# Twenty idle products at the head, memsets and setup work moved behind first score tiles, own tiles for the second piece's splits, and a new order of steps

**Profile.** How to read it: one execution, slowest core, us unless ns; L and a number is a source line. 1 busy time by engine, 2 the same in 40 slices (tenths; PEclk the granted TensorE clock), 3 DMA queues, 4 the chain that set the end, 5 groups by cost and what they waited for, 6 DMA issues and landing times.

```text
span 564.2 us, 12618 instructions
## 1 busy us (share of the span) xinstructions
PE 508.7 (90%) x3951; PEld 240.3 (43%) x4006; DVE 462.8 (82%) x847; ACT 445.3 (79%) x935; POOL 331.4 (59%) x688
## 2 busy tenths in 40 slices
PE   2377999979999999999999999999999999999984
PEld 1153435343444435453445435453445444543342
DVE  5788998987887998879887998879887999799423
ACT  1443988887978889888888889889888888888971
POOL 4372595455944586477755586478756556464650
PEclk9895999997999999999999999999999999999999
DMA  5485054010620153120720153110710104000000
GB/s 186 117 259 152 22 172 116 10 44 3 221 75 3 44 168 87 44 63 5 228 65 21 44 169 86 44 63 11 234 56 22 44 19 111 2 22 1 3 20 37
DMA packets 41298, 43.67 MB, mean 77 GB/s; under 512 B 2064, under 2 KB 39440, under 8 KB 41232
## 3 DMA queue, kind: packets, MB, share of 16 engines
q1 hardware_dynamic: 40944, 42.34, 24.8%
q10 hardware_dynamic: 288, 0.53, 0.3%
HBM read 21.50 MB, written 20.97 MB: 75 GB/s over the span
## 4 chain that ended last, share of the span: by engine, by line
PE 62%; DVE 17%; issue 8%; ACT 7%; POOL 5%; DMA 1%; ACTq 0%; DVEq 0%; another core or an unknown queue 0%; POOLq 0%
PE pv_ps L841 19%; PE s_ps L805 16%; PE st_ps L819 16%; DVE tops L1031 7%; PE mix_ps L733 5%; ACT probs L681 4%; DVE tops L1040 3%; PE mix_ps L747 1%; POOL diag L1152 1%; DVE xn L936 1%; PE mix_ps L778 1%; DVE scaled L1064 1%; POOL probs L1194 1%; PE mix_ps L784 1%; ACT sums_t L689 1%
## 5 line engine op out<-in xcount | busy, mean ns | idle before, releaser
L681 ACT ACTIVATE probs<-st_ps 128x512 f32<-128x512 f32 (+2 forms) x624 | 320.8, 577 | 55.9 <-PE st_ps L819 37.7
L1031 DVE TENSOR_REDUCE tops<-s_ps 128x1 f32<-128x512 f32 (+4 forms) x496 | 292.2, 631 | 47.0 <-PE s_ps L805 45.1
L805 PE MATMUL s_ps<-k_op,q_op 96*128 96x128 bf16 (+3 forms) x1152 | 218.5, 279 | 22.5 <-DVE tops L1031 10.0
L819 PE MATMUL st_ps<-q_op,k_op 128*128 128x512 bf16 (+3 forms) x713 | 201.9, 326 | 3.8 <-issue 1.5
L1194 POOL TENSOR_SCALAR_AFFINE_SELECT probs<-probs 128x128 f32<-128x128 f32 (+2 forms) x368 | 130.6, 369 | 126.4 <-ACT probs L681 116.7
L841 PE MATMUL pv_ps<-probs,v_op 128*32 128x512 f32 (+3 forms) x1536 | 156.4, 499 | 0.4 <-ACT probs L681 0.4
L805 PEld LDWEIGHTS s_ps<-k_op,q_op 96*128 96x128 bf16 x1152 | 93.9, 99 | 83.7 <-DVE tops L1031 25.9
L819 PEld LDWEIGHTS st_ps<-q_op,k_op 128*128 128x128 bf16 x768 | 67.8, 98 | 123.6 <-ACT probs L681 82.9
L1040 DVE TENSOR_REDUCE tops<-diag 128x8 f32<-128x1024 f32 x64 | 77.6, 1213 | 12.9 <-POOL diag L1152 12.8
L652 ACT ACTIVATE diag<-s_ps 128x512 f32<-128x512 f32 x128 | 79.4, 620 | 9.4 <-PE s_ps L805 9.4
L1152 POOL TENSOR_SCALAR_AFFINE_SELECT diag<-diag 128x1024 f32<-128x1024 f32 x64 | 70.3, 1099 | 5.5 <-ACT diag L652 5.1
(11 more groups left out here) (111 smaller groups left out, 410.1 us busy)
## 6 DMA issues: line engine op xcount, KB each, us to landing
split_dram<-qk_p SPq DMA_DIRECT2D x36, 384.0 KB, 3.4
q_op<-split_dram SPq DMA_DIRECT2D x32, 288.0 KB
k_op<-split_dram SPq DMA_DIRECT2D x32, 288.0 KB
out<-y SPq DMA_DIRECT2D x8, 256.0 KB, 2.0
split_dram<-qk_p SPq DMA_DIRECT2D x6, 288.0 KB, 4.0
split_dram<-probs SPq DMA_DIRECT2D x6, 288.0 KB, 3.9
x_all<-x SPq DMA_DIRECT2D x3, 512.0 KB, 6.9
split_dram<-qk_p SPq DMA_DIRECT2D x6, 96.0 KB, 2.1
```

Of the source, the lines that this page charges most:

```text
L681: act.activation(probs[:, buffer(n, t, RING, NAU), 0:w], st_ps[:, buffer(n, t, STBANKS, NAU), 0:w], ACT.Exp, scale=SCALE)\
L805: mm = pe.matmul(s_ps[:, buffer(n, t, SBANKS, NSU), c * w:(c + 1) * w], q_op[0:MROW, t % OPS, h, P * i:P * (i + 1)], k_op[0:MROW, t % OPS, ...
L819: mm = pe.matmul(st_ps[:, buffer(n, t, STBANKS, NAU), c * nq:(c + 1) * nq], k_op[:, t % OPS, h, P * kb:P * (kb + 1)], q_op[:, t % OPS, h, ...
L1031: dve.tensor_reduce(tops[:, half, i % 4, heads[0]:heads[-1] + 1, slot], s_ps[:, buffer(n, t, SBANKS, NSU), 0:len(heads) * nk * P].rearrang ...
```

**Timings so far.**

| what | value |
|---|---|
| median of three runs | 566.7 us (565.84 to 567.51) |
| the profiled execution's own time | 565.91 us |
| its span in the profile | 564.2 us |
| TensorE (matmul) busy | 508.7 us, 90% |
| VectorE busy | 462.8 us, 82% |
| ScalarE busy | 445.3 us, 79% |
| GpSimd busy | 331.4 us, 59% |
| mean granted TensorE clock | 0.975 of full |

**Task.**

```python
xn = layernorm(x)                                    # no affine, eps 1e-5
xh = xn.reshape(4, 1024, 16, 8).transpose(0, 2, 1, 3)
q, k, v = split(xh @ Wqkv + bqkv, 3)                 # the same 8x24 weight for all 16 heads
att = (q @ k^T) / sqrt(8)
att = softmax(att * tril(ones, k=-1))                # masked scores are 0, not -inf
s = (att @ v).reshape(4, 1024, 128) @ Wr + br
g = silu(fp8_e4m3(clip(xn / input_scale)) * input_scale @ (weight_fp8 * weight_scale)^T + bias)
out = x + s * g
```

**Change tried.** Twenty products of the bf16 identity run on TensorE as soon as the identity is there; their result is not used. The first three-row memset waits for the first piece's normalised rows. The rows of operand sets 1 and 2 are set behind score units 5 and 16 of step 0, no longer in one go ahead of them. The splits and the transposed rows of piece 1 go to a tile of their own (qk_p1) and to y3, no longer to tiles of the ring probs, and the first exponential's waits for them go, while y3's first writer now has such waits. The setup of the weights and the counts moves from FIRST to BETWEEN. A diagonal mask comes directly behind its score unit. The tables of the order are new.

```diff
--- before.py
+++ after.py
@@ -64,13 +64,14 @@
 FINE = 16.0
 MEASURED = ((PB, CB), (0, PB), (CB, 2 * CB), (2 * CB, NBLK))
 XS = 3
-KEY_ORDER = (2, 6, 4, 5, 0, 3, 7, 1)
+WARM = 20
+KEY_ORDER = (2, 0, 5, 6, 7, 4, 1, 3)
 DIAG_GAP = (2, 3)
 
 
@@ -138,12 +139,12 @@
 NMASK = len(MASKED)
 RING = 13
 SBANKS, STBANKS = 3, 3
-PV_AT = ((9, 12, 17, 17, 24, 27, 30, 31, 36, 40, 40, 42), (10, 14, 16, 19, 24, 31, 32, 32, 38, 38, 41, 41))
-SU_AT = (1, 1, 2, 3, 4, 5, 6, 7, 7, 8, 9, 11, 12, 13, 13, 14, 15, 16, 17, 18, 20, 21, 22, 23, 24, 25, 26, 27, 29, 29, 30, 32, 33, 34, 34, 35, 37, 37, 38)
+PV_AT = ((8, 12, 17, 19, 21, 21, 30, 33, 36, 42, 42, 42), (7, 10, 17, 17, 24, 24, 30, 30, 34, 41, 41, 43))
+SU_AT = (1, 1, 2, 3, 4, 5, 6, 7, 7, 8, 10, 11, 12, 13, 13, 14, 15, 16, 18, 18, 19, 21, 22, 23, 25, 26, 26, 27, 29, 29, 30, 32, 32, 33, 34, 35, 35, 38, 38)
 assert all(at > units[-1] for ats in PV_AT for at, units in zip(ats, PV_UNITS))
 
 DIAG_DONE = [n for n, u in enumerate(SU) if u[0]][1::2]
-MASK_DELAY = 1
+MASK_DELAY = 0
 MASK_AFTER = {min(n + MASK_DELAY, (HALF1 if n < HALF1 else NSU) - 1): k for k, n in enumerate(DIAG_DONE)}
 DIAG_DELAY = 5
 DIAG_AFTER = {min(n + DIAG_DELAY, (HALF1 if n < HALF1 else NSU) - 1): k for k, n in enumerate(DIAG_DONE)}
@@ -152,14 +153,14 @@
 
 LAST_FINISH = {35: ['divide', 'times'], 36: ['fill ot'], 37: ['read ot']}
 
-LEFT_FINISH = [('divide', 1), ('read ot', 1), ('store', 0), ('read y', 0), ('fill y', 0), ('times', 1), ('add', 0), ('store', 1), ('read y', 1), ('add', 1), ('fill ot', 1), ('fill y', 1)]
-PREPARE = {'norm': 1, 'fill xt': 4, 'read xt': 4, 'scan': 12, 'fill q': 12, 'read q': 12, 'mid q': 13, 'low q': 18, 'fill k': 15, 'read k': 17, 'mid k': 18, 'low k': 25, 'split': 28, 'scale': 32, 'fill v': 40, 'read v': 40, 'fill suf': 51, 'read suf': 56}
-FFN = {'halve': 6, 'near': 26, 'far': 31, 'fill ffn': 60, 'read ffn': 60, 'tanh': 61, 'gate': 63}
-FINISH = {'divide': 33, 'times': 49, 'fill ot': 65, 'read ot': 65, 'fill y': 68, 'read y': 68, 'add': 68, 'store': 73}
-AT = ({'max 0': 2, 'fill out 0': 7, 'read out 0': 7, 'fill rows 0': 10, 'read rows 0': 11, 'v': 25, 'fill rows 1': 31, 'read rows 1': 31, 'fill out 1': 34, 'read out 1': 37, 'weight 0': 16, 'weight 1': 38, 'parts 0': 0, 'parts 1': 27, 'load 1': 0, 'load 0': 35}, {'max 0': 2, 'fill out 0': 5, 'read out 0': 5, 'fill rows 0': 7, 'read rows 0': 7, 'v': 16, 'fill rows 1': 31, 'read rows 1': 31, 'fill out 1': 33, 'read out 1': 34, 'weight 0': 3, 'weight 1': 31, 'parts 0': 0, 'parts 1': 27, 'load 1': 4, 'load 0': 22})
+LEFT_FINISH = [('read ot', 1), ('store', 0), ('divide', 1), ('times', 1), ('store', 1), ('read y', 0), ('add', 0), ('fill y', 0), ('fill ot', 1), ('fill y', 1), ('read y', 1), ('add', 1)]
+PREPARE = {'norm': 1, 'fill xt': 5, 'read xt': 4, 'scan': 12, 'fill q': 12, 'read q': 12, 'mid q': 13, 'low q': 24, 'fill k': 15, 'read k': 18, 'mid k': 25, 'low k': 25, 'split': 28, 'scale': 28, 'fill v': 41, 'read v': 40, 'fill suf': 54, 'read suf': 55}
+FFN = {'halve': 9, 'near': 31, 'far': 39, 'fill ffn': 59, 'read ffn': 60, 'tanh': 62, 'gate': 62}
+FINISH = {'divide': 46, 'times': 45, 'fill ot': 65, 'read ot': 65, 'fill y': 67, 'read y': 67, 'add': 67, 'store': 71}
+AT = ({'max 0': 2, 'fill out 0': 7, 'read out 0': 7, 'fill rows 0': 10, 'read rows 0': 10, 'v': 22, 'fill rows 1': 32, 'read rows 1': 31, 'fill out 1': 27, 'read out 1': 32, 'weight 0': 9, 'weight 1': 35, 'parts 0': 0, 'parts 1': 26, 'load 1': 2, 'load 0': 31}, {'max 0': 4, 'fill out 0': 6, 'read out 0': 6, 'fill rows 0': 8, 'read rows 0': 7, 'v': 23, 'fill rows 1': 32, 'read rows 1': 32, 'fill out 1': 30, 'read out 1': 33, 'weight 0': 5, 'weight 1': 34, 'parts 0': 0, 'parts 1': 27, 'load 1': 0, 'load 0': 15})
 
 
 def step_order(parity):
@@ -269,9 +270,23 @@
 
 
 
-FIRST = [('SETUP', 'measure', 0), ('SETUP', 'statistics', 0), ('PREPARE', 'norm', 0), ('SETUP', 'measure', 1), ('PREPARE', 'fill xt', 0), ('SETUP', 'statistics', 1), ('PREPARE', 'norm', 1), ('SETUP', 'counts', 0), ('PREPARE', 'read xt', 0), ('PREPARE', 'read q', 0), ('PREPARE', 'fill q', 0), ('PREPARE', 'mid q', 0), ('PREPARE', 'mid k', 0), ('PREPARE', 'fill k', 0), ('PREPARE', 'read k', 0), ('PREPARE', 'read xt', 1), ('PREPARE', 'fill xt', 1), ('PREPARE', 'third q', 0), ('PREPARE', 'third k', 0), ('PREPARE', 'low q', 0), ('PREPARE', 'mid q', 1), ('PREPARE', 'low k', 0), ('PREPARE', 'fill q', 1), ('SETUP', 'first operands', 0), ('PREPARE', 'fill k', 1), ('PREPARE', 'read q', 1), ('PREPARE', 'read k', 1), ('PREPARE', 'third q', 1), ('PREPARE', 'third k', 1), ('PREPARE', 'mid k', 1), ('PREPARE', 'low q', 1), ('PREPARE', 'low k', 1), ('SETUP', 'first operands', 1), ('SETUP', 'weights', 0)]
-BETWEEN = {('measure', 2): -1, ('statistics', 2): -1, ('scan', 0): 0, ('fill v', 0): 2, ('read v', 0): 2, ('scale', 0): 1, ('fill suf', 0): 4, ('read suf', 0): 4, ('fill v', 1): 10, ('read v', 1): 10, ('scan', 1): 12, ('scale', 1): 16, ('fill suf', 1): 14, ('read suf', 1): 13}
-ONCE = ("measure", "statistics")
+FIRST = [('SETUP', 'measure', 0), ('SETUP', 'statistics', 0), ('PREPARE', 'norm', 0),
+         ('SETUP', 'measure', 1), ('PREPARE', 'fill xt', 0), ('SETUP', 'statistics', 1),
+         ('PREPARE', 'norm', 1), ('PREPARE', 'read xt', 0), ('PREPARE', 'read q', 0),
+         ('PREPARE', 'fill q', 0), ('PREPARE', 'mid q', 0), ('PREPARE', 'mid k', 0),
+         ('PREPARE', 'fill k', 0), ('PREPARE', 'read k', 0), ('PREPARE', 'read xt', 1),
+         ('PREPARE', 'fill xt', 1), ('PREPARE', 'third q', 0), ('PREPARE', 'third k', 0),
+         ('PREPARE', 'low q', 0), ('PREPARE', 'mid q', 1), ('PREPARE', 'low k', 0),
+         ('PREPARE', 'fill q', 1), ('SETUP', 'first operands', 0), ('PREPARE', 'fill k', 1),
+         ('PREPARE', 'read q', 1), ('PREPARE', 'read k', 1), ('PREPARE', 'third q', 1),
+         ('PREPARE', 'third k', 1), ('PREPARE', 'mid k', 1), ('PREPARE', 'low q', 1),
+         ('PREPARE', 'low k', 1), ('SETUP', 'first operands', 1)]
+BETWEEN = {('weights', 0): -1, ('counts', 0): 8, ('rows', 1): 5, ('rows', 2): 16,
+           ('measure', 2): -1, ('statistics', 2): -1, ('scan', 0): 0, ('fill v', 0): 2,
+           ('read v', 0): 2, ('scale', 0): 1, ('fill suf', 0): 4, ('read suf', 0): 4,
+           ('fill v', 1): 10, ('read v', 1): 10, ('scan', 1): 12, ('scale', 1): 16,
+           ('fill suf', 1): 14, ('read suf', 1): 13}
+ONCE = ("measure", "statistics", "weights", "counts", "rows")
 MEASURE = {(0, 0, 16): 3, (0, 1, 8): 4, (0, 1, 20): 5, (0, 1, 32): 6}
 STATISTICS = (1, 0, 6)
 
@@ -357,6 +372,7 @@
         qk_f = sb("qk_f", [P, 2, PT])
         qk_r = sb("qk_r", [P, 2, PT])
         qk_p = sb("qk_p", [P, 2, NP3, PT], BF16)
+        qk_p1 = sb("qk_p1", [P, 2, NP3, PT], BF16)
         suf_t = sb("suf_t", [P, PT])
         carry = sb("carry", [P, PIECES + B])
         xs = sb("xs", [P, XS, PT])
@@ -396,7 +412,7 @@
             return pv_ps[:, :] if kind == "xt" and p == 1 else mix_ps[:, :]
 
 
-        for name in """waited x_loaded0 x_loaded1 x_loaded2 x_loaded3 x_loaded4 early_loaded late_loaded
+        for name in """waited warm_done x_loaded0 x_loaded1 x_loaded2 x_loaded3 x_loaded4 early_loaded late_loaded
                 stats_done mean_done norm_ready sqrt_done setup_dve
                 pool_const rows_set zeros_set by_full wf_scaled wf_ready
                 rstd_ready weights_used count_ready xn_ready xt_full xt_copied qk_full qk_hi qk_float qk_res qk_mid qk_low
@@ -438,12 +454,12 @@
         def parts(p):
 
             if isinstance(p, int) and p == 1:
-                return probs[:, 0:NP3, :].bitcast(BF16).rearrange("p c (s t) -> p s c t", s=2)
+                return qk_p1[:, :, :, :]
             return qk_p[:, :, :, :]
 
         def turned(p):
 
-            return probs[:, NP3, :] if isinstance(p, int) and p == 1 else xn_t
+            return y3[:, :, :].rearrange("p n d -> p (n d)") if isinstance(p, int) and p == 1 else xn_t[:, :]
 
         def products(engine, stage, p):
 
@@ -466,6 +482,10 @@
                 engine.wait_ge(S["y2_done"], p + 1)
                 if later(p):
                     engine.wait_ge(S["stored"], 16 * p)
+                else:
+                    engine.wait_ge(S["v_full"], AHEAD)
+                    engine.wait_ge(S["scanned"], AHEAD)
+                    engine.wait_ge(S["xs_done"], AHEAD)
                 engine.tensor_tensor(y3[:, :, :], y2[:, :, :], x_all[:, bass.ds(blk, PB), :], ALU.add)\
                     .then_inc(S["y3_done"], 1)
 
@@ -587,7 +607,7 @@
                         act.wait_ge(S["v_full"], p)
                         act.wait_ge(S["scanned"], p)
                         act.wait_ge(S["xs_done"], p)
-                    act.activation(turned(p)[:, :], small_bank("xt", p), ACT.Copy).then_inc(S["xt_copied"], 1)
+                    act.activation(turned(p), small_bank("xt", p), ACT.Copy).then_inc(S["xt_copied"], 1)
                 elif stage in ("read q", "read k"):
                     side = int(stage == "read k")
```

(30 more changed lines are left out.)

**Outcome.** Faster: a run takes 1.5% less time than it did.

The changed kernel takes 558.1 us (median of four runs, 557.96 to 558.38) where the kernel before takes 566.9 us beside it: 8.8 us less, a ratio of 0.985 with the interval 0.983 to 0.986. The forecast was 562.4 us, with a range that ended at 559.3. The two spans of the profiles differ by 7.7 us and not by 8.8: the profiled execution of the kernel before took 565.9 us, 1.0 us less than the median, that of the changed kernel 558.2 us.

What follows compares the result with a forecast made beforehand. The head was taken as a chain, then VectorE's pace to the first maxima, then TensorE's. Head gains 1.5 - 0.5 + 1.5 + 0.8 + about 1 gave 566.7 - 4.3 = 562.4 us, 8 in 10 between 559.3 and 565.4.

Steps and rivals of the forecast that it cites:

- Twenty idle products end before the normalised rows come, and the first projections are fast: Head: idle products, some 6.5 us, end before about 8 us; gains 1.5 us on first projections, about 0.4 per transpose set.
- VectorE's tiny mean is held up by GpSimd's memset: Head: mean takes 1.70 us beside the 3-row memset; holding that back gains 1.5 us, second piece's statistics repay perhaps 0.5.
- The first scores come 4.3 us earlier: End of the head's chain: 1.5 - 0.5 + 1.5 + 0.8 + about 1 of gaps closing, 4.3 us in all.
- Nothing after gives it back: After the first scores: VectorE and then TensorE are full, so the head's 4.3 us last to the end.
- The middle is full, so the new order counts as zero: Middle: TensorE busy 386.8 of 400 us, so reordering has at most 13 us to win, as much reason to lose; zero.
- The other side, a further stretch of halved clock by the idle products: Strongest contrary case: halved clock, or TensorE starved 0.4 us a step; 6 us lost, ending at 568.5 us; slower given 0.06.

**Why the prediction was wrong.**

It was right in sign and in what the head gains at the first scores, and wrong in both other steps of its sum: that nothing after gives the head's gain back, and that the new order is worth nothing. They erred in opposite directions and did not cancel.

The main cause of the measured 8.8 us is the new order of the steps. With the order's tables alone put into the kernel before, the time is 559.2 us against 566.8; with all the rest of the change and the old order it is 566.05 us, a ratio of 1.000 (0.9985 to 1.0016). Below, "maxima" are the row maxima of a half step, of which there are 32; the steady part is from the 7th to the last of them, in the kernel before from 145.5 to 527.6 us.

- *Twenty idle products end before the normalised rows come, and the first projections are fast.* Right, nearly. The products took 6.66 us, estimated at 6.5, and ended at 8.60 us; the last normalised rows were ready at 7.9 us, so the first transposes came 0.7 us later than they could have; four records of the projections fell from 3.78 to 1.98 us. The weight loads between the idle products start 0.43 us apart up to 6.5 us and eight more fit into 1.6 us behind that: they ran at half pace first. The Trainium skill, "TensorE: Matmul & The Clock Gate", Part 1, says that the engine starts throttled at 1.2 GHz and that its activity releases the full 2.4 GHz; this spacing agrees, though the granted clock reads 1.00 from 0 to 15 us in both kernels. No run leaves out the idle products alone, so that they are what made the projections fast is argued from these lengths.
- *VectorE's tiny mean is held up by GpSimd's memset.* Right: 1.70 us became 0.17 us. The Trainium skill, "SBUF — State Buffer", Who interferes with whom, says that the two engines share a pair of ports and that copies, casts and tensor-scalar operations of VectorE can block on it, while a reduction doesn't. The lengths here agree: beside memsets the mean took 1.70 us, a cast 2.29 and two copies 2.05, and a reduction its usual 1.21.
- *The first scores come 4.3 us earlier.* Right but for a little: 3.9 us.
- *Nothing after gives it back.* This step failed. From the first score product to the first maxima the changed kernel takes 26.25 us instead of 21.58, and the head's 3.9 us are lost. The counts, a setup step of one cast and two copies on VectorE, were moved behind score unit 8, where they stand beside the memsets that were moved behind unit 5, and the three instructions, which took 0.6 us, now take 4.3 us of VectorE's time, in the very stretch that VectorE sets. The forecast had seen the same lock on the mean, with its price, and counted moving the counts as free: it looked at what left the wait for the loads and not at what it would stand beside. With the counts alone put back ahead of the loads, the first maxima come at 45.53 us instead of 50.07, and the kernel takes 553.3 us.
- *The middle is full, so the new order counts as zero.* This step failed too, and it is the larger one. TensorE's busy share of 386.8 in 400 us was read as "at most 13 us to win", and the expectation was set at the middle of win and loss. But the order alone brought 7.6 of the 8.8 us. It took 4.65 us from 382.14 in the steady part, where the mean row hid what the waits show: VectorE waited 10.8 us there for GpSimd's diagonal mask, which the change puts directly behind its score unit, and the mask stood in the chain that ended last for 1.4% of the middle, 5.3 us. Neither is seen in the changed kernel. Of those 4.65 us, 2.45 come from the order of key blocks, the places of the products and the mask's place (put alone into the kernel before, they gave 379.69 us for the stretch and 563.85 us in all), and 2.2 from where the small work stands. That the mask's wait was the cause of a given part is argued from the waits and the chain, not shown by a run of its own. Nor was 13 us of idle time a bound that tells what an order can bring: TensorE's busy time in the steady part fell too, by 3.0 us.
- *What wasn't looked at:* the one irregular stretch of the middle, near 125 us. The clock row of the page before shows 0.7 in one of its forty slices there. The new order saves 3.26 us in it, from the 5th to the 7th maxima: TensorE stands idle for 1.9 us instead of 3.1, and its clock doesn't fall behind that. Taking out the two loads of ScalarE's tables there made the kernel before 2.4 us faster and the changed one 0.4 us, which is within the scatter of its runs, so they are a part of the loss and not the whole. That the idle time is what lets the clock fall is argued from the traces: one more kernel, with the order of products and the mask's place alone, had a gap of 1.9 us as well, a small one behind it, and a falling clock.
- *The other side, a further stretch of halved clock by the idle products:* the clock is indeed lower from 35 to 60 us in the changed kernel (0.50 in every window of 5 us there; before, 0.50 from 45 to 55 us and 0.68 behind that). Behind the first maxima, at 50 us, it cost little: from the 1st to the 5th it is 60.05 us against 59.94. Ahead of them it is not the idle products' doing alone: with them in place and the counts put back ahead of the loads, the clock reads 1.00 from 30 to 40 us.

The order alone makes the head 2 us longer up to the first maxima (51.27 us instead of 49.32), and the head's changes together bring it back to 50.07. Whether the 1.2 us between the order alone, 559.2 us, and the whole change, 558.1 us, are these or the scatter of the runs stays open; the intervals overlap.

**What to carry to other kernels.**

When work is moved, price it at the place it goes to: what will stand beside it on the engine that shares its ports, and is that stretch the one its own engine sets? A mean busy share of 97% doesn't say that an order is worth nothing; cut both the steady part and every irregular stretch at the same pieces of work, and look at who waits for whom there. A single low digit of TensorE's clock in an otherwise full middle is worth a look of its own, at how long TensorE stood idle just ahead of it and for what.

**What the hardware showed that I had not expected.**

- A memset of 3 rows of 2048 columns takes 1.80 us, as long as one of 64 rows (1.80 us).
- VectorE's cast, issued at 30.49 us during one memset of GpSimd, did not run when that ended at 31.01 us: the next memset is listed from 30.95 us, and the cast ended at 32.78 us with that one. It was held through both. The third memset, listed from 32.81 us, came behind it; in the kernel it waits for the second one by a semaphore, and the second doesn't wait for the first. This is one case, and no run changed these waits.
- The granted clock of the window from 0 to 5 us reads 1.00 while the idle products' weight loads are 0.43 us apart, twice the 0.2 us of the last eight. From 10 to 15 us it reads 1.00 in both kernels too, while four records of the first projections take 3.78 us in one and 1.98 us in the other. At the very start of a span the spacing of like instructions tells the pace, and the clock's column does not.
- Two table loads of 1.28 us each, near 125 us, made their stretch 2.1 us longer in one order and 0.4 us in the other.
